# A four-layer graph network: inputs by lanes, packed weights, smaller first pieces, 64x64 filter tiles and new engine orders

## The chip, the cores and the metric

The kernel runs on the 8 cores of one Trainium2 chip. Each core has 16 of the 128 graphs and works alone. The time is the device time of the slowest core, in microseconds (us). PE is the matmul engine, ACT the activation engine, DVE the vector engine, POOL the second elementwise engine, and SP the engine that issues the transfers (DMAs) here.

## The reference

A batch of 128 graphs with 64 nodes of 128 features and a dense 64x64 adjacency goes through four residual layers, each ahead of it a layer norm and a ReLU:

```
h = relu(layernorm(x)); x = x + layer(h, adj)

layer 0: g[i,j,:] = exp(c * (e[i,j] - offsets)^2)            # 64 Gaussians of each pair
         Wf = (softplus(g @ W1.T + b1) - ln2) @ W2.T + b2    # pair -> 128 -> 128
         y[i] = sum_j (h @ Wa.T)[j] * Wf[i,j] * A[i,j]^2 ;  y = ssp(y @ Wd1.T + bd1) @ Wd2.T + bd2
layer 1: h = mobius_add(mobius_matvec(W, h), hyp_bias)       # in the Poincare ball
         x_loc[i,j] = logmap(h[i], h[j])
         att[i,j] = sigmoid(silu([x_self, x_loc] @ att_w1.T + b) @ att_w2.T + b)
         out = expmap(mlp([x_self, sum_j att * mask * x_loc]), h), then logmap0, silu, expmap0
layer 2: d^-1/2 adj d^-1/2 @ h @ W + b
layer 3: where(deg > 0, adj.T @ (h Ws) / max(deg, 1) + h Wr, 0), then [h, messages] @ W_upd
```

## The kernel before

All is float32. A tile is two graphs (128 nodes on the 128 partitions), so a core has 8 tiles; the tiles form groups of 4, 3 and 1.

Layer 0 goes over pairs. `load_adj` (L460) broadcasts the adjacency of a tile over 64 partitions a graph into one of three buffers G of 128x4096 (2.1 MB). ACT turns it in place, in two halves of 2048 columns, into the Gaussians: `squares` (L1008) and `gauss` (L1014, exp). Eight units a tile (64 in all) follow: PE's `filters` F (L740) multiplies by W1, a 64x128 weight tile for each of the two graphs, 512 pairs each, into `pre`; ACT's `softplus` E (L1022); PE's `messages` M (L752), two a unit, with 128x128 weights; DVE's `product` P (L1762) with the sender features; PE's `sums` S (L773) adds over senders, one for two units. The trace shows two records for each float32 matmul, so one filter is 4 records, a message 8, a sum 32. The start makes the sender features RF from x: layer norm on DVE and ACT, transposes (L956), products with Wa (L966, tiles of 128x64).

Layer 1 has four steps a tile, 32 in all: POOL's outer products `outer` O (L638) of the blocks a_by_i and a_by_j, PE's `inputs` I (L792), ACT's `silu` T (L1031), PE's `dots` D (L810, four column tiles of 128x32). The row loads R (L481 and L484, 16 DMAs a tile) bring h by pairs from DRAM.

Around them stand chains of small steps for each group g: a (lead: the end of layer 0 and the hyperbolic map, up to the group's h), b (pair: the values of pairs), c (mix: the attention sum, MLP and expmap), d (last: layers 2 and 3). On SP chain b has four steps: the store of hw (L499), of U (L503), the loads of vt (L509) and of a_by_j (L517), and c stores att (L525) and reads it back as f_pat (L531). M on SP loads the adjacency by nodes: its first step the rows (L544, L545), its second the blocks (L549, L551) for layers 2 and 3.

Nothing is scheduled: the table ORDER gives each engine a list of tokens (A, R, M, b0, c0 for SP, F, M, S, I, D and the chains for PE, ...), and `run` (L164) writes the program by taking the next step of each token in that order. An engine works its list from the front; a step that waits holds all behind it. For SP it reads

```
"A*4 M A*2 b0 R*2 b0*3 R*2 b1 M R b1*3 c0 R*2 b2 R c1 b2*3 c2 d0 d1 d2"
```

The first of b's four steps is the hw store. The table of ACT's functions is loaded again (L999, ACT_TABLE_LOAD) whenever the function asks for another set, as between exp and softplus.

## Time and profile before

| what | us |
|---|---|
| median of 3 runs | 479.98 |
| lowest and highest | 478.56, 499.21 |
| the profiled execution | 484.93 |
| its span on the slowest core (core 5 of 8) | 483.1 |
| spans of the other cores | 470.0 to 480.5 |

The span is the time from the first to the last instruction of one core; the 1.8 us between it and the execution's own time lie around it. The profile also shows how long each engine was busy in the span: PE 380.4 us, ACT 310.1, DVE 273.3, POOL 89.1. An engine counts as busy while an instruction of it runs; registers, semaphores and the issuing of transfers are not counted. A row "[3.55 <-DMA f_gauss]" says how long the engine stood idle ahead of the row and what it waited for last.

### The profile page before, as it was taken

The numbers are of one execution on the slowest core, as the hardware profiler recorded it, in microseconds if no ns is written. First come the engines' busy times: TensorE is split into PE (matmuls) and PEld (weight loads), VectorE is DVE, ScalarE is ACT, GpSimd is POOL, SyncE is SP. The second block draws the span as 40 slices with busy tenths as digits, with TensorE's granted clock in tenths as the row PEclk, the third lists the DMA queues.
The fourth block names the chain that finished last, engine by engine and source line by source line (L and its number), as shares of the span: only waits on it lengthen the run. The fifth ranks groups of instructions, "written<-read, shape, count | busy, mean of one in ns | idle before, by whom it ended". The sixth has DMA issues, their size and how long they took to land.

```text
span 483.1 us, 10581 instructions; the slowest of 8 cores (470.0 to 483.1 us)
## 1 busy us (share of the span) xinstructions
PE 380.4 (79%) x4048; PEld 266.8 (55%) x4048; DVE 273.3 (57%) x977; ACT 310.1 (64%) x403; POOL 89.1 (18%) x145
## 2 busy tenths in 40 slices
PE   0797999999999999999999879952898218745343
PEld 0565877877768786788678645421554006434231
DVE  4253433443534378867957662663738962876862
ACT  1877989894865959942734868883649834832321
POOL 4220010100000000011015434413423234012010
PEclk9998899999999999999999988985789857855555
DMA  8889453506425080005750262262650420000000
GB/s 170 129 185 214 91 113 66 110 3 130 90 65 111 3 174 3 1 3 129 96 73 2 39 97 44 78 120 66 102 69 3 88 56 5 24 3 22 1 16 5
DMA packets 38353, 33.78 MB, mean 70 GB/s; under 512 B 15136, under 2 KB 36768, under 8 KB 37152
## 3 DMA queue, kind: packets, MB, share of 16 engines
q1 hardware_dynamic: 38304, 33.11, 35.5%
q8 instruction: 32, 0.52, 0.5%
q14 instruction: 17, 0.14, 0.1%
HBM read 29.17 MB, written 3.67 MB: 68 GB/s over the span
## 4 chain that ended last, share of the span: by engine, by line
PE 45%; DMA 16%; ACT 11%; SPq 10%; DVE 10%; issue 8%; POOL 1%; DVEq 0%; ACTq 0%; POOLq 0%
PE PS L752 16%; DMA f_gauss<-in_adj 12%; PE PS L740 8%; PE PS L792 6%; SPq L447 4%; PE PS L773 3%; PE PS L810 3%; SPq L481 3%; PE PS L824 2%; ACT f_h L1031 2%; DVE f_small L1238 2%; SPq L484 2%; ACT L999 2%; PE PS L840 2%; ACT f_gauss L1008 2%
## 5 line engine op out<-in xcount | busy, mean ns | idle before, releaser
L1762 DVE TENSOR_TENSOR f_prod<-PS,f_rf 128x512 f32<-128x512 f32 x128 | 87.9, 690 | 93.1 <-PE PS L752 92.2
L752 PEld LDWEIGHTS PS<-w_W2T,f_h 128*128 128x128 f32 x1024 | 121.7, 194 | 28.5 <-issue 25.1
L752 PE MATMUL PS<-w_W2T,f_h 128*128 128x128 f32 x1024 | 133.4, 284 | 0.5 <-ACT f_h L1022 0.4
L1022 ACT ACTIVATE f_h<-PS,c_b 128x1024 f32<-128x1024 f32 x64 | 68.3, 1111 | 37.3 <-PE PS L740 37.1
L1031 ACT ACTIVATE f_h<-PS,c_att_b 128x1024 f32<-128x1024 f32 x64 | 67.9, 1109 | 23.2 <-PE PS L792 22.8
L740 PE MATMUL PS<-f_gauss,W1two 64*128 64x512 f32 x256 | 67.8, 638 | 5.2 <-ACT f_h L1022 3.5
L999 ACT ACT_TABLE_LOAD x46 | 59.0, 1283 | 0.8
L638 POOL TENSOR_TENSOR f_gauss<-a_by_i,a_by_j 128x256 f32<-128x256 f32 x64 | 39.2, 639 | 63.0 <-PE PS L792 35.1
L792 PE MATMUL PS<-f_gauss 32*128 32x128 f32 x768 | 33.4, 315 | 15.1 <-issue 9.4
L792 PEld LDWEIGHTS PS<-f_gauss 32*128 32x128 f32 x768 | 28.5, 215 | 29.8 <-issue 20.9
L810 PE MATMUL PS<-f_h,w2sel 128*32 128x512 f32 x256 | 38.2, 675 | 6.3 <-ACT f_h L1031 6.3
L1008 ACT ACTIVATE f_gauss<-f_gauss,c_off 128x2048 f32<-128x2048 f32 x16 | 31.4, 1997 | 9.6 <-DMA f_gauss<-in_adj 9.6
L740 PEld LDWEIGHTS PS<-f_gauss,W1two 64*128 64x128 f32 x256 | 21.7, 189 | 23.6 <-issue 14.6
L773 PE MATMUL PS<-f_prod,f_sel 128*32 128x128 f32 x1024 | 34.2, 275 | 0.0
L612 POOL COPY f_sel<-f_at 64x64 f32<-64x64 f32 x16 | 4.8, 300 | 154.8 <-PE PS L773 154.2
L773 PEld LDWEIGHTS PS<-f_prod,f_sel 128*32 128x32 f32 x1024 | 26.7, 110 | 7.2 <-issue 3.0
L1014 ACT ACTIVATE f_gauss<-f_gauss 128x2048 f32<-128x2048 f32 x16 | 30.0, 1906 | 0.1
L1238 DVE TENSOR_TENSOR b_small<-b_small 128x3 f32<-128x3 f32 (+7 forms) x111 | 20.2, 182 | 3.6
L1047 ACT ACTIVATE f_gauss<-PS 128x512 f32<-128x512 f32 (+2 forms) x15 | 6.8, 452 | 21.7 <-PE PS L818 14.1
L1238 DVE TENSOR_TENSOR f_small<-f_small 128x4 f32<-128x4 f32 (+2 forms) x105 | 18.7, 178 | 3.1 <-ACT f_small L1138 0.3
L818 PE MATMUL PS<-ident,f_gauss 128*128 128x128 f32 x16 | 4.4, 399 | 17.8 <-DVE f_gauss L1242 8.5
L1242 DVE SCALAR_TENSOR_TENSOR b_small<-b_small 128x3 f32<-128x3 f32 (+4 forms) x69 | 14.3, 207 | 2.3
(243 smaller groups left out, 416.0 us busy)
## 6 DMA issues: line engine op xcount, KB each, us to landing
f_gauss<-in_adj SPq DMA_DIRECT2D x14, 1024.0 KB, 12.5
f_gauss<-hw_d SPq DMA_DIRECT2D x96, 64.0 KB
f_gauss<-in_adj SPq DMA_DIRECT2D x4, 512.0 KB, 9.5
f_prod<-hw_d SPq DMA_DIRECT2D x32, 64.0 KB
att_d<-a_att SPq DMA_DIRECT2D x3, 256.0 KB, 2.1
x<-in_x SPq DMA_DIRECT2D x2, 256.0 KB, 3.7
f_at<-in_adjT SPq DMA_DIRECT2D x2, 256.0 KB, 10.9
hw_d<-b_xc SPq DMA_DIRECT2D x2, 256.0 KB, 2.4
```

What stands on the lines that cost most here:

```text
L638: GP.tensor_tensor(OUTER[s % OUTER_BUFS][:, j], by_i.unsqueeze(3).broadcast_to(shape), BY_J[:, 2 * k:2 * k + 2, tile, j, :].unsqueeze(2).b ...
L740: last = PE.matmul(pre(n)[:, graph, :], W1two[halves[graph], :], G[tile % G_BUFS][halves[graph], part * BANK:(part + 1) * BANK], start=Tru ...
L752: last = PE.matmul(post(m)[:, b_of * P:(b_of + 1) * P], H[n % H_BUFS][:, graph, b_of * P:(b_of + 1) * P], W["W2T"][:], start=True, stop=True)
L773: last = PE.matmul(to[rows_of(c)], SEL[tile % SEL_BUFS][:, graph, 4 * batch + 16 * half + b_of, :], PR[m % PR_BUFS][:, b_of, :], start=Fal ...
L792: last = PE.matmul(PS[:, (4 * s + c) % IN_BANKS, (2 * j + u) * P:(2 * j + u + 1) * P], ROWS[n][rows_of(c), 2 * k + u, j, :], OUTER[s % OUT ...
L810: last = PE.matmul(PS[part:part + 32, Z_BANK, :].rearrange("p (b x) -> p b x", b=2), w2sel[:, 32 - lane:64 - lane], SI[(2 * s + h) % SI_BU ...
L999: A.preload_act_table_set(name)
L1008: A.activation(half, half, ACT.Square, bias=cols["off"][:]).then_inc(s_diff, 1)
L1022: A.activation(H[n % H_BUFS][:], pre(n), ACT.Softplus, bias=cols["b1"][:]).then_inc(s_ssp, 1)
L1031: A.activation(SI[p % SI_BUFS], PS[:, first:first + 2, :].rearrange("p b n -> p (b n)"), ACT.Silu, bias=cols["att_b1"][:]).then_inc(s_silu, 1)
L1238: V.tensor_tensor(o, x, y, op).then_inc(*own.gives(*gives))
L1762: V.tensor_tensor(PR[m % PR_BUFS], post(m).rearrange("p (b f) -> p b f", b=4), rf, MU).then_inc(s_prod, 1)
```

## The change

- **Layouts.** The host gives x, adj and adjT by lanes (what a partition reads is contiguous), adjT also by rows, and takes the output by lanes. Fourteen weights and five columns go into three packs, one transfer each. The kernel issues 240 DMAs instead of 256.
- **Start.** The first adjacency comes in three pieces (of a quarter, a quarter and a half), each with its Square and exponential; the exponential's table is loaded first. x and the feature preparation (token X on PE and DVE, I on ACT) come in halves and stand in the tables, PE's first filter ahead of them; tile 1's load stands right behind the third piece, ahead of the other weights. The preparation's space moves from the products' buffer into the third G buffer, so the load of tile 2 waits for the features.
- **Filters.** Each 64x128 weight tile is split into two of 64x64.
- **Fewer small operations** on DVE: the mix chain 90 to 76 steps, of which three go to the end of the pair chain (50 to 51); the lead chain 78 to 73; norms and denominators are worked out from products that are there already.
- **New orders** on all five engines: layer 0 holds 54 runs of filters instead of 39, 82 of messages instead of 66 and 30 of sums instead of 31, since now mostly single filters alternate with messages. SP's second M stands behind the steps of chain b2. PE has an input step ahead of the two matmuls that end chain c1's attention MLP input (L917, L919 before; L972, L974 after).
- A function `keep_busy` with a token K is added; K does not occur in the table.

```diff
-        "A*4 M A*2 b0 R*2 b0*3 R*2 b1 M R b1*3 c0 R*2 b2 R c1 b2*3 c2 d0 d1 d2"),
+        "A L*2 M L*2 A*2 L A*4 b0*4 R*4 b1 R b1*3 c0 R*2 b2 R c1 b2*3 M c2 d0 d1 d2"),
...
+    def piece(tile, at):
+
+        pairs = G[tile % G_BUFS][:].rearrange("p (h q x) -> p h q x", h=2, x=BANK)
+        if tile:
+            return pairs[:, at]
+        return pairs[:, :, at] if at < 2 else pairs[:, :, 2:]
...
             if tile >= G_BUFS:
                 SP.wait_ge(s_pre, (tile - G_BUFS + 1) * PARTS)
+            elif tile == 2:
+                SP.wait_ge(i_rf, 4)
...
+        for half in range(2):
+            SP.dma_start(X[:, HALF_TILES[half]], d["x_in"][:, HALF_TILES[half], :]).then_inc(d_x[half], 16)
         load_first_adj(0)
         load("w1")
-        load("wa")
         load_first_adj(1)
         load("w2")
-        load("at")
-        load("hb")
-        load("bias")
-        load("mid")
-        load("att")
-        load_adj(1)
-        for to, src in later_weights:
-            SP.dma_start(to, src).then_inc(d_later, 16)
-        main = {"A": each(load_adj, range(2, TILES)), "R": each(load_rows, range(TILES)), "M": each(load_adjacency, ["rows", "blocks"])}
+        load_first_adj(2)
+        main = {"A": each(load_adj, range(1, TILES)), "L": each(load_weights, ["at", "bias", "hb", "att", 0]),
+                "R": each(load_rows, range(TILES)), "M": each(load_adjacency, ["rows", "blocks"])}
...
         def filters(n):
...
-            if s < 2:
-                PE.wait_ge(s_gauss, 2 * tile + s + 1)
+            if n in (0, 2, 4):
+                PE.wait_ge(s_gauss, 1 + n // 2)
+            if tile and s < 2:
+                PE.wait_ge(s_gauss, 2 * tile + s + 2)
             before(PE, s_ssp, n - 1)
             for graph in range(2):
-                last = PE.matmul(pre(n)[:, graph, :], W1two[halves[graph], :],
-                                 G[tile % G_BUFS][halves[graph], part * BANK:(part + 1) * BANK], start=True, stop=True)
+                for half in halves:
+                    last = PE.matmul(pre(n)[half, graph, :], W1two[halves[graph], half],
+                                     G[tile % G_BUFS][halves[graph], part * BANK:(part + 1) * BANK],
+                                     start=True, stop=True)
...
-        for c in (1, 3):
-            A.wait_ge(i_rf, c + 1)
-            A.activation(RFN[:, 4 * c:4 * c + 4], RF[c], ACT.Copy).then_inc(i_out_late, 1)
-        softplus(0)
-        softplus(1)
+        table("exp_and_others")
...
             stt(U[:, tiles_of(g)], pm, -1.0, pn, MU, MU, gives=(b["U"], g))
             yield
+            ts(sF("x2_1"), x2_all[:, tiles_of(g)], -1.0, MU, 1.0, AD)
+            ts(sF("lam"), sF("x2_1"), MIN_NORM, MA)
+            recip(sF("lam"), sF("lam"), gives=(b["lam"], g))
+            yield
...
-            tt(sF("n2"), sF("ch"), x2, MU)
-            yield
-            tt(sF("e1"), sF("cu"), sF("hu"), MU)
-            yield
-            stt(sF("n2"), sF("e1"), 2.0, sF("n2"), MU, AD)
-            yield
-            tt(sF("n2"), sF("n2"), sF("ch"), MU)
-            yield
-            tt(sF("e1"), sF("cu"), sF("cu"), MU)
-            yield
-            tt(sF("e1"), sF("e1"), sF("n1"), MU)
-            yield
-            tt(sF("n2"), sF("n2"), sF("e1"), AD)
-            yield
```

How the orders move instructions, at three places. First the start of ACT's program: L1008 and L1014 before, L1074 and L1080 after, are the squares and exponentials of the adjacency, L1022 and L1086 the softplus, f_prod (before) and the small f_gauss (after) the feature preparation. Before:

```order
L1187 ACT_TABLE_LOAD
L1187 ACTIVATE f_prod<-f_prod 128x1024
L1008 ACTIVATE f_gauss<-f_gauss,c_off 128x2048
L999 ACT_TABLE_LOAD
L1014 ACTIVATE f_gauss<-f_gauss 128x2048
L1192 ACTIVATE f_prod<-PS 128x1024
L1008 ACTIVATE f_gauss<-f_gauss,c_off 128x2048
L1014 ACTIVATE f_gauss<-f_gauss 128x2048
L1197 ACTIVATE f_rf<-PS 128x512 x2
L999 ACT_TABLE_LOAD
L1022 ACTIVATE f_h<-PS,c_b 128x1024 x2
```

After:

```order
L1064 ACT_TABLE_LOAD
L1256 ACTIVATE f_gauss<-f_gauss 128x512
L1074 ACTIVATE f_gauss<-f_gauss,c_off 128x2x512
L1080 ACTIVATE f_gauss<-f_gauss 128x2x512
L1074 ACTIVATE f_gauss<-f_gauss,c_off 128x2x512
L1080 ACTIVATE f_gauss<-f_gauss 128x2x512
L1256 ACTIVATE f_gauss<-f_gauss 128x512
L1064 ACT_TABLE_LOAD
L1086 ACTIVATE f_h<-PS,w_pack 128x1024
L1260 ACTIVATE f_gauss<-PS 128x512
```

The pieces are of 1024 columns (2x512) instead of 2048, two of them stand ahead of the first softplus, and only half of the feature preparation does.

Second, PE in layer 0, some way in: filters are L740 before and L782 after, messages L752 and L794, sums L773 and L817. Before:

```order
L752 MATMUL PS<-w_W2T,f_h 128x128 x12
L773 MATMUL PS<-f_prod,f_sel 32x128 x16
L752 MATMUL PS<-w_W2T,f_h 128x128 x8
L740 MATMUL PS<-f_gauss,W1two 128x512 x4
L752 MATMUL PS<-w_W2T,f_h 128x128 x8
L773 MATMUL PS<-f_prod,f_sel 32x128 x16
L752 MATMUL PS<-w_W2T,f_h 128x128 x8
L740 MATMUL PS<-f_gauss,W1two 128x512 x4
L752 MATMUL PS<-w_W2T,f_h 128x128 x4
```

After:

```order
L782 MATMUL PS<-f_gauss,w_pack 64x512 x4
L794 MATMUL PS<-w_pack,f_h 128x128 x4
L782 MATMUL PS<-f_gauss,w_pack 64x512 x4
L794 MATMUL PS<-w_pack,f_h 128x128 x8
L782 MATMUL PS<-f_gauss,w_pack 64x512 x4
L794 MATMUL PS<-w_pack,f_h 128x128 x8
L782 MATMUL PS<-f_gauss,w_pack 64x512 x4
L794 MATMUL PS<-w_pack,f_h 128x128 x4
L817 MATMUL PS<-f_prod,f_sel 32x128 x16
```

Two filters (four matmuls) stood in one run and now one filter (four smaller matmuls) does, between runs of one or two messages.

Third, the middle of layer 1. On SP, from the hw store of group 1 (L499 before, L534 after) on; L549 and L551 are the adjacency blocks, L481 and L484 the row loads of tile 4 (L516 and L519 after). Before:

```order
L499 DMA hw_d<-b_xc 128x3x128 x2
L499 DMA hw_d<-b_sq 128x3x128 x2
L549 DMA f_sel<-in_adjT 64x8x64 x2
L551 DMA f_sel<-in_adj 64x8x64 x2
L481 DMA f_gauss<-hw_d 16x8x128 x2
L484 DMA f_gauss<-hw_d 8x8x256 x2
L481 DMA f_gauss<-hw_d 16x8x128 x2
L484 DMA f_gauss<-hw_d 8x8x256 x2
```

After:

```order
L534 DMA hw_d<-b_xc 128x3x128 x2
L534 DMA hw_d<-b_sq 128x3x128 x2
L516 DMA f_gauss<-hw_d 16x8x128 x2
L519 DMA f_gauss<-hw_d 8x8x256 x2
L516 DMA f_gauss<-hw_d 16x8x128 x2
L519 DMA f_gauss<-hw_d 8x8x256 x2
```

The blocks are gone from between the store and the row loads. On ACT, around b_xc of group 2, the copy that its hw store waits for (a_att is what the att store of group 1 waits for; L1031 and L1095 are the silu). Before:

```order
L1047 ACTIVATE b_poy<-PS 128x64
L1031 ACTIVATE f_h<-PS,c_att_b 128x1024 x2
L1111 ACTIVATE b_xc<-PS 128x128
L1031 ACTIVATE f_h<-PS,c_att_b 128x1024 x2
L999 ACT_TABLE_LOAD
L1142 ACTIVATE f_small<-f_small 128x4
L999 ACT_TABLE_LOAD
L1040 ACTIVATE a_att<-PS,c_att_b 128x16x16 x2
```

After:

```order
L1095 ACTIVATE f_h<-PS,w_pack 128x1024
L1175 ACTIVATE b_xc<-PS 128x128
L1095 ACTIVATE f_h<-PS,w_pack 128x1024 x6
L1064 ACT_TABLE_LOAD
L1206 ACTIVATE f_small<-f_small 128x4
L1180 ACTIVATE b_py<-b_pa 128x64
L1181 ACTIVATE b_pm<-b_pm 128x64
L1064 ACT_TABLE_LOAD
L1104 ACTIVATE a_att<-PS,c_att_b 128x16x16 x2
```

The copy now has six silu behind it where it had two.

## Rows read from the trace of the kernel before

**Rows 1.** Windows, core 5: us, then busy us (x instructions) by engine, PE clock, DMA share, GB/s.
```profile
46.30:270.00 223.70, 222.69 (x2357) 171.03 (x2356) 123.43 (x284) 160.83 (x168) 19.03 (x32) 0.99 0.35 70
315.40:334.80 19.40, 5.47 (x27) 2.18 (x20) 10.60 (x41) 12.82 (x21) 2.57 (x5) 0.72 0.48 91
381.00:394.50 13.50, 0.90 (x3) 0.50 (x3) 9.20 (x42) 7.37 (x24) 5.18 (x6) 0.53 0.47 95
394.50:467.20 72.70, 42.16 (x270) 28.18 (x270) 49.97 (x269) 29.03 (x73) 13.17 (x20) 0.59 0.03 10
```

**Rows 2.** Timeline of the start: start, us, engine, line, op, out<-in, idle before.
```profile
12.12 2.00 ACT L1008 ACTIVATE f_gauss<-f_gauss,c_off 128x2048 f32<-128x2048 f32 x1 [2.81 <-DMA f_gauss<-in_adj]
...
17.48 2.08 PE L740 MATMUL PS<-f_gauss,W1two 64*128 64x512 f32 x4 [1.76 <-ACT f_gauss L1014]
...
19.49 5.62 PE L966 MATMUL PS<-w_WaT,f_prod 128*64 128x128 f32 x64
...
27.07 2.12 ACT L1022 ACTIVATE f_h<-PS,c_b 128x1024 f32<-128x1024 f32 x2
...
39.30 3.89 ACT L1008 ACTIVATE f_gauss<-f_gauss,c_off 128x2048 f32<-128x2048 f32 x2 [3.55 <-DMA f_gauss<-in_adj]
```

**Rows 3.** Timeline of ACT, 40 to 66 us.
```profile
54.09 1.28 ACT L999 ACT_TABLE_LOAD   x1
55.42 2.12 ACT L1022 ACTIVATE f_h<-PS,c_b 128x1024 f32<-128x1024 f32 x2
```

**Rows 4.** Chain of waits in layer 0: start us, us, what.
```profile
59.22 1.98 PE PS L752 x16
61.21 1.92 PE PS L740 x8
63.12 1.09 PE PS L752 x8
...
182.97 1.06 PE PS L740 x4
```

**Rows 5.** Chain of waits in layer 1, the dots.
```profile
301.80 1.00 PE PS L810 x8
```

**Rows 6.** Groups by line and form: PE's weight loads.
```profile
L740 PEld LDWEIGHTS PS<-f_gauss,W1two 64*128 64x128 f32 x256 | 21.7, 189 | 23.6 <-issue 14.6 <-ACT f_h L1022 5.4
...
L886 PEld LDWEIGHTS PS<-b_ht 128*64 128x64 f32 x32 | 1.2, 137 | 1.9 <-issue 1.9
```

**Rows 7.** Timeline of SP, 300 to 392 us.
```profile
311.94 1.40 SPq L549 DMA_DIRECT2D f_sel<-in_adjT  x2
...
314.76 2.18 SPq L481 DMA_DIRECT2D f_gauss<-hw_d  x2
...
323.63 0.94 SPq L503 DMA_DIRECT2D u_d<-n_u  x2
...
387.18 0.40 SPq L525 DMA_DIRECT2D att_d<-a_att  x1
```

**Rows 8.** Timeline of POOL, 330 to 410 us.
```profile
333.51 5.91 POOL L638 TENSOR_TENSOR f_gauss<-a_by_i,a_by_j 128x256 f32<-128x256 f32 x10 [11.93 <-DMA a_by_j<-u_d]
...
402.64 4.66 POOL L638 TENSOR_TENSOR f_gauss<-a_by_i,a_by_j 128x256 f32<-128x256 f32 x8 [5.68 <-DMA a_by_j<-u_d]
```

**Rows 9.** Timeline of ACT, 374 to 382 us.
```profile
375.48 2.12 ACT L1031 ACTIVATE f_h<-PS,c_att_b 128x1024 f32<-128x1024 f32 x2 [0.45 <-PE PS L792]
...
380.43 0.84 ACT L1040 ACTIVATE a_att<-PS,c_att_b 128x256 f32<-128x256 f32 x2
```

**Rows 10.** Timeline of DVE, 318 to 324 us.
```profile
320.57 0.64 DVE L1242 SCALAR_TENSOR_TENSOR n_u<-b_pm,b_pn 128x192 f32<-128x192 f32 x1
```

**Rows 11.** Chain of waits around the matmuls of chain c1.
```profile
403.27 1.28 PE PS L919 x2
404.55 1.67 PE PS L792 x32
```

**Rows 12.** Groups by line and form: DVE's small steps.
```profile
L1238 DVE TENSOR_TENSOR f_small<-f_small 128x3 f32<-128x3 f32 x35 | 6.4, 182 | 1.0
```

More of the change, by code:

```diff
@@ L154, in before, with times_of @@
             engine.wait_ge(*self.last)
+def times_of(engine, token):
+    turns = [turn.partition("*") for turn in ORDER[engine].split()]
+    return sum(int(times or 1) for name, _, times in turns if name == token)
 def each(step, items):
@@ L420, in write_program @@
+    PIECES = [(0, at) for at in range(3)] + [(tile, at) for tile in range(1, TILES) for at in range(2)]
     transfers = {
-        "w1": [(W1two[0:NG, :], t["W1T"]), (W1two[NG:P, :], t["W1T"]), (cols["b1"][:], column(t["L0_gnn_b1"]))],
+        "w1": [(packs[0][:], t["pack0"])],
         "hb": [(rows["hb"][:], across(t["L1_gnn_b_lin"]))],
-        "at": [(AT[rows_], t["adjT"].rearrange("b j i -> j b i")) for rows_ in halves],
-        "wa": [(W["WaT"][:], t["WaT"])],
-        "w2": [(W["W2T"][:], t["W2T"]), (rows["b2"][:], across(t["L0_gnn_b2"]))],
@@ L578, in then @@
             pool.before(GP)
+        then(GP.memset(less[:], -LN2), (i_less, 0))
         for graph in range(2):
@@ L813, in dots, with keep_busy @@
             last.then_inc(s_dot, 1)
+        def keep_busy():
+            before(PE, s_silu, 8 * TILES if reached[0] == 4 * TILES else 2 * reached[0] - 1)
+            if met[0]:
+                PE.wait_ge(s_ssp, met[0])
+            if reached[0]:
+                PE.wait_ge(s_prod, 2 * UNITS)
+            PE.matmul(PS[:, 4 * reached[0] % IN_BANKS, :], less[:], less[:].unsqueeze(1).broadcast_to([P, 4, P]),
+                      start=True, stop=True)
         def turn(n, g, src):
@@ new lines, in masks @@
+        def masks():
+            V.wait_ge(i_ident, 3)
+            own.before(V)
+            V.tensor_tensor(same[:], ident[:, 0:NODES], ident[:, NODES:P], AD).then_inc(*own.gives())
+            rsum(by_a[:], ident[:].rearrange("p (b a) -> p a b", a=A_BLOCK))
+            halves_of = ident[:].rearrange("p (b u m) -> p u m b", u=2, m=BLOCK)
+            rsum(by_m[:], halves_of[:, 0])
+            rsum(upper[:, 0:BLOCK], halves_of[:, 1])
+            rsum(upper[:, BLOCK:BLOCK + 1], upper[:, 0:BLOCK])
+            tt(by_m[:], by_m[:], upper[:, BLOCK:BLOCK + 1].broadcast_to([P, BLOCK]), AD, gives=(i_masks, 1))
```

334 lines of the change are left out of this document (181 added, 153 removed), and 49 rows, old and new, of the table ORDER.

## The prediction

> **What bounds the kernel now.** I read the busy time by stretch first. From 46.3 to 270 us PE is busy 222.69 of 223.70 us while ACT has 160.83 and DVE 123.43: the layer-0 stretch is bound by PE alone, and whatever it starts earlier, or holds less of, comes off its end one for one [rows 1]. After it PE is no longer the bound all the time. There are two holes: 315.4 to 334.8 with 5.47 us of PE, and 381 to 394.5 with 0.90; then 72.7 us from 394.5 on where no engine is full and DVE leads (49.97), the chains of small dependent steps of the groups 1 and 2 [rows 1]. So four kinds of place can pay: the start, PE's content in layer 0, the two holes, and the last chains.
>
> The timeline of the start shows a chain of waits, not work. The first Square waits for its half of the adjacency until 12.12, the first filter runs at 17.48, the first softplus only at 27.07, and at 39.30 ACT is held 3.55 us by the transfer of the next tile [rows 2]. Tile 1's first units (the ninth and on) then pass the softplus until 55.42 + 2.12 = 57.5 [rows 3].
>
> **The change part by part.** *Start.* Before the first Square, 0.52 MB of x and 1.05 MB of adjacency (half a tile) have to land, and it begins at 12.12 after a first issue at 0.74, which is 138 GB/s [rows 2]. After the change the first piece is a quarter, so 1.05 MB, landing about 0.74 + 7.6 = 8.4. Its Square and exponential are half of 2.00 and about 1.9, and the exponential's table is there: the first filter at some 10.5 instead of 17.48. ACT then has another piece (2 us), one copy (about 1) and a table load (1.28 as in [rows 3]) before the first softplus: about 17, where the page of before has 27.07 [rows 2]. The rest of the old start (transposes, feature products) is not gone; it is spread between messages, and its products of 5.62 us [rows 2] still cost PE, but now beside ACT's softplus. Lead at the first softplus: 10. It must survive until PE is the bound: five softplus stand ahead of 46.3, so the 223.7 us hold 59 units [rows 1], at most 3.8 each, and eight from 17 end at 47, where before the eighth ended at 57.5. Tile 1 is now asked for right behind the last piece, so 0.52 + 2.1 + 2.1 MB and weights at the same rate land near 36, and Square and exponential (4) make 40, before 47. So I take 10; bounds 5 (tile 1 lands at about 41 and ACT stands again as at 39.30) and 12 (faster transfers).
>
> *Switches.* In the chain two filters of one run take 1.92 and one takes 1.06, sixteen message records 1.98 and eight 1.09 [rows 4]. Both leave 0.2 that doesn't grow with the run: each time PE goes from one shape to another it pays 0.2. Read off the order, layer 0 has 39 runs of filters before and 54 after, 66 and 82 of messages, 31 and 30 of sums: 31 more, 31 x 0.2 = +6.2 us.
>
> *64x64 tiles.* A filter becomes four matmuls of half the width instead of two. If the four tiles run side by side, the streaming time stays 0.86. The row for the 128x32 tiles speaks for that: eight records of 512 columns, where the filter of 64x128 has four, end within 1.00 [rows 5], against 1.06 for the four [rows 4]. What may go down is the load ahead of a run: 189 ns for a 64x128 tile, 137 for the nearest row with 64 columns [rows 6]; 54 x 0.052 = -2.8. Bounds: 0, and all of the switch into a filter, 54 x 0.2 = -10.8. I take 2.8. So layer 0 ends 10 - 6.2 + 2.8 = 6.6 us earlier (from 5 - 6.2 = -1.2 to 12 - 6.2 + 10.8 = 16.6).
>
> The Trainium skill, "TensorE: Matmul & The Clock Gate", Part 3, says under "The mechanism" that a weight load overlaps with running matmuls only when its row group differs; two halves of the columns share their row group. The row of 1.00 disagrees for 32-wide columns and no row here shows 64-wide ones in pairs; by that rule the sum would rise by the price of the third rival.
>
> *First hole.* Here SP works through the queue: adjacency blocks from 311.94 to 314.76, then the row loads, then at once at 323.63 the store of U, and POOL has waited 11.93 us when a_by_j lands at 333.51 [rows 7, 8]. The change takes the blocks out (2.8) and moves each step of pair chain 1 on ACT one input earlier, two silu of 1.06 (2.1) [rows 9]. The queue would be free 4.9 earlier. U was written by 320.57 + 0.64 = 321.21 [rows 10], 2.4 before its store, and comes 2.1 earlier: 4.5 is what both allow. Bounds 0 and 4.9. The blocks' four issues now stand behind the store, vt and a_by_j of group 2; their first reader is the first product of chain d0, near 408, and they would be issued before 400, so I cost that at nothing (if the cover fails, 2.8).
>
> *Second hole.* The att store of chain c1 goes out at 387.18 [rows 7], though a_att was ready at 380.43 + 0.84 = 381.27 [rows 9]: it stands behind the sixteen issues of row load 7, which follow the store of group 2. ACT's copy that this store waits for has six silu behind it instead of two: four silu earlier, 4 x 1.06 = 4.2, within the 5.9 that the store waits. But PE's table now places an input step ahead of the two matmuls of c1 that began at 401.65. The outer products for it start only when a_by_j lands, at 402.64 [rows 8]. With all 4.2 earlier: 398.4, two products of 0.58, the input's 1.67 [rows 11], so the matmuls begin at 401.3 and end 2.9 later (1.62, as 403.27 is reached from 401.65, and 1.28) at 404.2; in the old order the two matmuls would end at 400.4 and the input at 402.0. Loss 2.2, so 4.2 - 2.2 = 2.0. Bounds: -3.9 (nothing gained, and the matmuls wait for the old a_by_j and the input: 402.64 + 1.2 + 1.7 - 401.65) and 4.2.
>
> *Small steps.* The mix chain has 14 fewer small steps (90 to 76), of which three go to the end of the pair chain. A step costs 182 ns and about 0.02 of issue [rows 12]: 0.2. Chains c1 and c2 stand in the 72.7 us, one behind the other: 2 x 14 x 0.2 = -5.6; c0 and the five steps off each lead chain lie beside PE work and give nothing. Bounds 0 and 5.6.
>
> The rest I cost at nothing: packed weights and by-lane layouts save 16 issues of SP in a stretch where SP has time once tile 1 is asked for, one table load less lies beside PE, and the changed orders on DVE and POOL in layer 0 lie beside a full PE.
>
> Sum: 6.6 + 4.5 + 2.0 + 5.6 = 18.7 off the profiled execution's 484.93 (span 483.1): 466.2. That execution is 4.95 above the median of 479.98, so I predict 461.3, say 461.
>
> **The rivals.** First, the second half gives nothing: each hole is filled by another wait (the last outer products, the sigmoid of the next group, DVE's other chain) and only 6.6 remain, 473.4. For it: in both holes two or three queues are late within a few us of each other. Against it: SP's rows show queue order as the cause. Second, it gives more: the switch into narrower tiles is nearly hidden and the lead is 12, 16.6 + 4.5 + 4.2 + 5.6 = 30.9, 449. For it: PE carries the whole of layer 0; against: switch costs are the same for shapes as different as filters and messages [rows 4]. Third, slower: the two column halves of a row half don't run side by side. Then eight records take 1.71 instead of 0.86, 64 x 0.855 = +54.7 on the bound engine, 516. It eats the gain from 18.7 / 64 = 0.29 us per filter, and makes it slower by 2% from 0.44. For it: the start's 128x64 tiles took 5.62 for 64 records [rows 2], no sign of two at a time, though on a slow clock; against: the 1.00 [rows 5].
>
> **How the numbers follow.** Forecast 0.62, first rival 0.17, second 0.14, third 0.07. The forecast's own range is 452 to 470, from moving its lead and wait terms to their bounds. The third, and half of the first, are what I leave out: 447 to 476. About 2% is what a measurement tells from no change: 470.4 and 489.6. Faster: 0.58 of the forecast, all of the second, a little of the first, 0.74; same 0.19; slower 0.07.
>
> **What would show it.** First softplus near 17 and the first input step of layer 1 some 6 us earlier; a single filter of at most 1.06 in the chain, two in a run at most 1.92; the store of U within 0.5 us of n_u; the att store of c1 within 1 us of a_att; c2's chain shorter by 2.8. A filter of 1.9 would make all of it wrong, and a PE that waits in layer 0 would make the first term wrong.

## The result, and the profile after

The changed kernel takes 489.65 us in the median of five runs against 479.49 for the kernel before on the same chip: a ratio of 1.016 with a 95% interval of 1.0108 to 1.0213. It is 1.6% slower. The prediction was 461, with 0.07 for slower. Both the direction and the size were wrong. In some executions the cores of one die, sometimes of both, run at a lower clock and take longer; ratios and means of cores leave these out, medians count them.

The two traces, milestone by milestone, as means over the 8 cores of each profiled execution ("forecast" is the term of the prediction):

| stretch | before | after | difference | forecast |
|---|---|---|---|---|
| ninth message of PE begins | 45.4 | 42.2 | -3.2 | -10 |
| first input step of layer 1 begins | 262.5 | 270.0 | +7.5 | -6.6 |
| from there to the att store of c1 | 116.3 | 111.0 | -5.3 | -8.7 (4.5 + 4.2) |
| att store of c1 to the last dots | 33.0 | 37.2 | +4.1 | +2.2 |
| last dots to the end | 64.3 | 61.9 | -2.4 | -5.6 |
| span, mean of the cores | 476.1 | 480.1 | +4.0 | -18.7 |

The slowest core decides. The cores' spans in the profiled execution of after (before: 470.0 to 483.1):

```profile
core 0: 485.1 us, clock 0.884
core 1: 474.8 us, clock 0.891
...
core 5: 477.2 us, clock 0.882
core 6: 486.0 us, clock 0.880
core 7: 486.7 us, clock 0.877
```

Three cores are some 9 us behind the others, of which 2.7 stand ahead of the ninth message. The busy time by stretch on core 7, the same stretch as the first of [rows 1]:

```profile
core 7: us, PE busy (x) PEld busy (x) DVE busy (x) ACT busy (x) POOL busy (x), PEclk, DMA share, GB/s
46.30:270.00 223.70, 220.61 (x2509) 160.60 (x2508) 119.76 (x276) 158.03 (x165) 17.15 (x30) 0.98 0.32 68
```

PE is still the bound of layer 0, but 3.1 us of it are now idle, and it holds 2509 matmul records where it held 2357.

**The start** (ACT and PE on core 7, against [rows 2]):

```profile
12.82 1.15 ACT L1074 ACTIVATE f_gauss<-f_gauss,c_off 128x1024 f32<-128x1024 f32 x1 [5.25 <-DMA f_gauss<-in_adj]
...
21.18 1.11 ACT L1086 ACTIVATE f_h<-PS,w_pack 128x1024 f32<-128x1024 f32 x1
```

```profile
15.20 3.69 PE L782 MATMUL PS<-f_gauss,w_pack 64*64 64x512 f32 x16 [15.20 <-ACT f_gauss L1080]
...
22.35 1.97 PE L794 MATMUL PS<-w_pack,f_h 128*128 128x128 f32 x8 [2.77 <-ACT f_h L1086]
...
26.07 1.97 PE L1038 MATMUL PS<-w_pack,f_gauss 128*64 128x128 f32 x32
```

The first piece holds half the bytes and still lands later than the half of before did (12.82 against 12.12). The first softplus came at 21.18, not at 17, and feature products (L1038) now stand between messages. The windows up to the first Square, of after on core 7 and of before on core 5, bear on why the piece is late:

```profile
0.00:12.80 12.80, 0.00 (x0) 0.00 (x0) 7.43 (x19) 1.91 (x2) 5.02 (x12) 1.00 0.82 98
```

```profile
0.00:12.10 12.10, 0.00 (x0) 0.00 (x0) 5.41 (x14) 2.34 (x2) 5.01 (x12) 1.00 0.82 170
```

The DMA engines are equally busy (0.82) and move 98 GB/s instead of 170. In the trace of after these bytes come mostly in packets of 2,048 bytes (527 of them, 0.29 us each in the mean); before, the adjacency came in packets of 8,192 bytes (171, 0.67 us each). By these times a packet of 2,048 bytes moves 7.1 KB in a microsecond and one of 8,192 bytes 12.2, which fits 98 and 170; no run changes the packets alone.

**The runs of layer 0** in the chain of waits of core 7, against [rows 4]:

```profile
60.73 1.09 PE PS L794 x8
61.82 1.02 PE PS L782 x8
62.84 1.98 PE PS L794 x16
...
162.54 1.88 PE PS L782 x16
```

A filter of four tiles takes 1.02 where one of two took 1.06, and two in a run 1.88 where they took 1.92; messages are unchanged. The load of a tile answers to [rows 6], from the groups by line:

```profile
L782 PEld LDWEIGHTS PS<-f_gauss,w_pack 64*64 64x64 f32 x512 | 14.8, 136 | 28.5 <-issue 22.9
```

**A stop that nobody had reckoned with.** In the chain of waits of core 7, PE stands in the middle of a run of sums:

```profile
171.62 1.67 PE PS L817 x56
173.29 3.09 issue
176.38 0.65 PE PS L817 x8
177.03 1.80 PE PS L927 x8
178.83 3.62 PE PS L794 x16
182.46 1.25 PE PS L782 x8
```

The run has 64 records; after 56 PE stands for 3.09 us with no semaphore, engine or transfer that it waits for ("issue"). Then sixteen message records take 3.62 us instead of 1.98. The windows around it, in the same columns, on core 7 and then on core 2, which has no stop:

```profile
166.00:170.00 4.00, 4.00 (x35) 3.02 (x34) 2.42 (x6) 3.97 (x10) 0.00 (x0) 1.00 1.12 233
170.00:174.00 4.00, 3.29 (x71) 2.99 (x70) 1.76 (x3) 3.97 (x4) 0.00 (x0) 1.00 1.08 225
174.00:178.00 4.00, 1.62 (x13) 1.23 (x13) 0.00 (x0) 1.58 (x9) 0.00 (x0) 0.76 0.02 4
178.00:182.00 4.00, 4.00 (x19) 4.00 (x20) 0.76 (x2) 0.00 (x0) 0.00 (x0) 0.50 0.02 4
182.00:186.00 4.00, 4.00 (x29) 1.89 (x28) 2.57 (x10) 2.21 (x2) 0.00 (x0) 0.89 0.00 0
```

```profile
166.00:170.00 4.00, 4.00 (x84) 3.68 (x83) 1.79 (x3) 3.97 (x4) 0.00 (x0) 1.00 1.03 213
170.00:174.00 4.00, 4.00 (x34) 3.07 (x34) 2.17 (x8) 2.11 (x10) 0.00 (x0) 1.00 0.04 8
```

On core 7 the granted clock falls with the stop to the lower level of 1.2 GHz (0.50) and is back at 0.89 four microseconds later. From message 65 to message 97 PE needs 60.6 to 60.8 us on the cores without a stop (1, 2, 4, 5) and 65.5 to 67.1 on 0, 6 and 7, so a stop costs 5 to 6. Core 3 has a shorter one (1.72 us), without the low clock.

What lies beside it is the load of the last adjacency tile, 2.1 MB:

```profile
163.62 1.09 SPq L495 DMA_DIRECT2D f_gauss<-in_adj  x2
```

While it runs, the DMA engines are full (shares of 1.12 and 1.08 in the windows), and PE's instructions come over them too: the page lists queue 8 of kind "instruction" with packets of 16,384 bytes. Their times around the load, and the instructions (matmuls, weight loads, semaphores) that PE had executed since the packet before when the late one began, worked out of the traces:

```
kernel, core    load issued    packet before    late packet    PE instructions between    stop
after 0         164.4          151.8            173.0          481                        3.1
after 6         166.0          153.4            174.8          481                        3.1
after 7         164.7          152.2            173.5          479                        3.1
after 3         161.5          149.0            169.0          418                        1.7
after 1         162.7          150.2            168.0          343                        none
after 2         160.8          148.6            165.6          319                        none
before 0        167.8          161.0            178.1          264                        none
before 5        171.2          164.5            181.6          263                        none
```

On the cores that stop, PE goes on 2.8 to 3.0 us after the late packet begins, and the four stop behind the same record of the program: PE has then executed 3515 instructions, as the trace records them, and 12 packets had begun ahead of the late one. Before the change a packet also waited 17 us, but PE took only some 15 instructions a microsecond from its buffer there and not 22. The change adds 256 matmul records and as many of weight loads, and puts the dense runs of sums (`S*2`, 64 records in 1.9 us) at this place.

**The end of layer 0**, chain of core 7:

```profile
271.72 1.01 PE PS L817 x32
272.73 2.54 issue
275.27 2.09 PE PS L836 x32
```

PE waits 2.5 us ahead of the first input step: the row loads stand on SP behind all four steps of pair chain 0 (b0*4 R*4; before: b0 R*2 b0*3).

**The holes of layer 1.** SP on core 7, against [rows 7], the att store and read of c1, and the store of U and a_by_j of group 2:

```profile
387.11 0.40 SPq L560 DMA_DIRECT2D att_d<-a_att  x1
393.30 2.50 SPq L566 DMA_DIRECT2D f_pat<-att_d  x4
395.85 1.05 SPq L538 DMA_DIRECT2D u_d<-n_u  x2
...
401.98 1.96 SPq L552 DMA_DIRECT2D a_by_j<-u_d  x4
```

ACT, against [rows 9], and the chain of waits around chain c1's two matmuls, against [rows 11]:

```profile
373.54 0.28 ACT L1175 ACTIVATE b_xc<-PS 128x128 f32<-128x128 f32 x1
...
383.93 0.84 ACT L1104 ACTIVATE a_att<-PS,c_att_b 128x256 f32<-128x256 f32 x2
```

```profile
402.16 1.62 PE PS L879 x6
403.78 2.99 issue
406.77 2.09 PE PS L836 x32
408.86 1.58 PE PS L972 x2
410.44 1.28 PE PS L974 x2
```

The att store stands 2.3 us behind a_att instead of 5.9. U's second store waits in SP's queue behind f_pat, as it did before, and a_by_j goes out at 401.98. The outer products begin at 405.48, 18.4 us behind the att store, where it was 15.5 (402.64 [rows 8] less 387.18 [rows 7]); on the mean core it is 17.9 instead of 16.8. PE waits 2.99 us for the input step that now stands ahead of the two matmuls.

### The profile page after: what moved, and what is told of

Read it like the earlier page. It is cut to its first block, busy times and chain, and to the rows that moved or that the text cites. A ratio compares the mean times of both kernels' runs of the same rounds, so it can differ in the third digit from the quotient of the medians.

```text
span 486.7 us, 11045 instructions; the slowest of 8 cores (474.8 to 486.7 us)
## 1 busy us (share of the span) xinstructions
PE 382.9 (79%) x4304; PEld 260.7 (54%) x4304; DVE 272.1 (56%) x940; ACT 309.7 (64%) x406; POOL 88.8 (18%) x145
## 3 DMA queue, kind: packets, MB, share of 16 engines
q1 hardware_dynamic: 31264, 33.11, 35.6%
## 4 chain that ended last, share of the span: by engine, by line
PE 64%; DVE 12%; ACT 7%; DMA 6%; issue 6%; SPq 4%; POOL 1%; DVEq 0%; POOLq 0%; ACTq 0%
PE PS L794 26%; PE PS L782 13%; PE PS L817 6%; PE PS L836 4%; PE PS L879 4%; DMA f_gauss<-in_adj 3%; ACT f_h L1095 2%; PE PS L895 2%; PE PS L855 2%; DMA f_prod<-hw_d 1%; SPq L516 1%; SPq L519 1%; DMA att_d<-a_att 1%; PE PS L873 1%; DVE f_small L1302 1%
## 5 line engine op out<-in xcount | busy, mean ns | idle before, releaser
L794 PEld LDWEIGHTS PS<-w_pack,f_h 128*128 128x128 f32 x1024 | 124.0, 195 | 43.7 <-issue 32.4
L794 PE MATMUL PS<-w_pack,f_h 128*128 128x128 f32 x1024 | 138.6, 286 | 3.1 <-ACT f_h L1086 2.8
L1086 ACT ACTIVATE f_h<-PS,w_pack 128x1024 f32<-128x1024 f32 x64 | 70.4, 1111 | 42.7 <-PE PS L782 39.4
L1095 ACT ACTIVATE f_h<-PS,w_pack 128x1024 f32<-128x1024 f32 x64 | 68.3, 1112 | 26.6 <-PE PS L836 25.0
L782 PE MATMUL PS<-f_gauss,w_pack 64*64 64x512 f32 x512 | 70.2, 634 | 15.2 <-ACT f_gauss L1080 15.2
L855 PE MATMUL PS<-f_h,w2sel 128*32 128x512 f32 x256 | 35.3, 633 | 5.2 <-ACT f_h L1095 5.1
L1074 ACT ACTIVATE f_gauss<-f_gauss,c_off 128x2048 f32<-128x2048 f32 (+1 forms) x17 | 32.1, 1896 | 8.7 <-DMA f_gauss<-in_adj 8.7
L817 PE MATMUL PS<-f_prod,f_sel 128*32 128x128 f32 x1024 | 34.4, 276 | 3.1 <-issue 3.1
L1080 ACT ACTIVATE f_gauss<-f_gauss 128x2048 f32<-128x2048 f32 (+1 forms) x17 | 30.4, 1807 | 0.2
L817 PEld LDWEIGHTS PS<-f_prod,f_sel 128*32 128x32 f32 x1024 | 26.8, 110 | 6.6 <-issue 4.1
L782 PEld LDWEIGHTS PS<-f_gauss,w_pack 64*64 64x64 f32 x512 | 14.8, 136 | 28.5 <-issue 22.9
L1111 ACT ACTIVATE f_gauss<-PS 128x512 f32<-128x512 f32 (+2 forms) x15 | 6.8, 451 | 25.5 <-PE PS L873 17.5
L1302 DVE TENSOR_TENSOR b_small<-b_small 128x3 f32<-128x3 f32 (+7 forms) x93 | 18.8, 202 | 2.8
L1306 DVE SCALAR_TENSOR_TENSOR b_small<-b_small 128x3 f32<-128x3 f32 (+4 forms) x72 | 14.1, 196 | 2.5
L873 PEld LDWEIGHTS PS<-ident,f_gauss 128*128 128x128 f32 x16 | 2.5, 191 | 23.2 <-DVE f_gauss L1306 12.2
## 6 DMA issues: line engine op xcount, KB each, us to landing
f_at<-in_adjT_rows SPq DMA_DIRECT2D x2, 256.0 KB, 18.4
```

What stands on the lines that cost most here:

```text
L782: last = PE.matmul(pre(n)[half, graph, :], W1two[halves[graph], half], G[tile % G_BUFS][halves[graph], part * BANK:(part + 1) * BANK], sta ...
L794: last = PE.matmul(post(m)[:, b_of * P:(b_of + 1) * P], H[n % H_BUFS][:, graph, b_of * P:(b_of + 1) * P], W["W2T"][:], start=True, stop=True)
L817: last = PE.matmul(to[rows_of(c)], SEL[tile % SEL_BUFS][:, graph, 4 * batch + 16 * half + b_of, :], PR[m % PR_BUFS][:, b_of, :], start=Fal ...
L855: last = PE.matmul(PS[part:part + 32, Z_BANK, :].rearrange("p (b x) -> p b x", b=2), w2sel[:, 32 - lane:64 - lane], SI[(2 * s + h) % SI_BU ...
L1074: A.activation(pairs, pairs, ACT.Square, bias=cols["off"][:]).then_inc(s_diff, 1)
L1080: A.activation(pairs, pairs, ACT.Exp, scale=COEFF).then_inc(s_gauss, 1)
```

## The experiments

The theory after the comparison, called the supply theory: the kernel is slower because PE's instructions come late during the last big load (5 us on some cores, so nearly always on the slowest one), because its work in layer 0 grew, and because the end of layer 0 and chain c1 have new waits. The rival: the new order of filters and messages alone makes it, and the stop is a bystander. Each ratio is to the kernel before, with its 95% interval; "mean core" is the mean span of a core (before: 475.1 to 475.9; after: 481.6).

| run | median us | ratio | mean core |
|---|---|---|---|
| late_load | 498.19 | 1.033 (1.026 to 1.040) | 490.0 |
| wide_filters | 486.51 | 1.011 (1.005 to 1.017) | 478.2 |
| merged_runs | 486.64 | 1.013 (1.008 to 1.018) | 478.7 |
| mlp_first | 487.64 | 1.012 (1.008 to 1.017) | 480.1 |
| late_one | 489.62 | 1.015 (1.004 to 1.025) | 480.9 |
| rows_early | 488.59 | 1.013 (1.004 to 1.023) | 482.1 |
| outer_together | 490.16 | 1.012 (0.997 to 1.027) | 480.2 |
| all_four | 483.51 | 1.000 (0.995 to 1.005) | 475.6 |
| mlp_path | 488.51 | 1.009 (1.002 to 1.015) | 478.9 |
| all_five | 477.80 | 0.990 (0.986 to 0.994) | 471.2 |
| load_in_halves | 490.77 | 1.012 (1.007 to 1.017) | 479.7 |
| before_64x64 | 481.15 | 0.993 (0.988 to 0.997) | 473.4 |

**late_load.** The last tile's load waits for three more units.

```diff
-                SP.wait_ge(s_pre, (tile - G_BUFS + 1) * PARTS)
+                SP.wait_ge(s_pre, (tile - G_BUFS + 1) * PARTS + (3 if tile == TILES - 1 else 0))
```

> The changed kernel with the last adjacency load (tile 7) held back by three filter units (about 11 us). Supply theory: in the changed kernel PE runs out of instructions on some cores, because the 16 KB refill of its instruction buffer waits behind the 2.1 MB of this load (gap of 3.1 us near 173, then some 5 us at the lower clock); held back, the load falls between two refills: no gap over 1.5 us in the sums on any core, and about 8 us less, 481 to 482. Work theory: the time went up because PE has more to do in layer 0 and the gap only happens to lie on the slowest core: 488 to 490.

The stop at 173 was gone on all 8 cores, and a longer one came: ACT's and PE's timeline on core 0.

```profile
186.44 2.00 ACT L1074 ACTIVATE f_gauss<-f_gauss,c_off 128x2048 f32<-128x2048 f32 x1 [11.23 <-DMA f_gauss<-in_adj]
```

```profile
194.14 1.98 PE L782 MATMUL PS<-f_gauss,w_pack 64*64 64x512 f32 x8 [10.03 <-ACT f_h L1086]
```

The Square of the late tile stands ahead of softplus in ACT's list, so PE waited for softplus 9.8 to 11.2 us on all cores. That the stop in the sums goes when the load is moved is shown; its price could not be read from this run.

**wide_filters.** The filters' tiles are 64x128 again, all else as after the change.

```diff
-                for half in halves:
-                    last = PE.matmul(pre(n)[half, graph, :], W1two[halves[graph], half],
-                                     G[tile % G_BUFS][halves[graph], part * BANK:(part + 1) * BANK],
-                                     start=True, stop=True)
+                last = PE.matmul(pre(n)[:, graph, :], W1two[halves[graph], :],
+                                 G[tile % G_BUFS][halves[graph], part * BANK:(part + 1) * BANK],
+                                 start=True, stop=True)
```

> The changed kernel with the filter's weight tiles undivided (64x128 again), all else as changed. Supply theory: 512 fewer instruction records for PE in layer 0, so the supply lasts over the load: no gap, -8, while each of 54 filter runs costs 1.06 instead of 1.02 (+2.2): 483 to 484. Work theory: only the loads count, +2.2: 491 to 492.

The stop in the sums was gone on all 8 cores. The same place in the chain of waits of core 3:

```profile
174.59 1.88 PE PS L816 x64
176.47 0.98 PE PS L926 x8
```

The late packet is as late as before (21.8 to 23.6 us behind the one ahead of it, more than on the cores that stopped), and PE executes as many instructions in that time, 459 to 490. What differs is the place in the program at which the fetched instructions end. Core 6 shows it:

```profile
177.48 0.42 PE PS L793 x2
177.90 0.57 issue
178.47 0.83 PE PS L793 x6
```

PE stands 0.57 us here, and goes on 2.8 us after its late packet has begun. It has executed 3259 instructions, with 11 packets begun ahead of the late one: one packet and exactly 256 instructions fewer than at the 3515 of the stops after the change, and at 3515 stand also all the stops in the sums of the runs below. So a packet holds 256 instructions, and PE stops because it has none left. At the 56th record of the sums PE has executed 3183 here, 76 short of the end, and spends the time until the packet lands on messages and a filter. Part of the cure is thus where the end falls, not the smaller number as such.

The filters themselves cost 1.9 us more (71.9 against 70.0 us of PE on the mean core), and still the mean core is 3.4 us faster. The intervals of the two ratios overlap (1.005 to 1.017 here, 1.011 to 1.021 for the changed kernel), and most of the loss stays: the stop is the smaller part of it.

**merged_runs.** Fourteen filters are moved up to the one ahead of them: 166 runs of filters, messages and sums became 141. One line of PE's table:

```diff
-        "F X M F X*2 M F M X M*2 F*2 X F M X M X M W M F W S*2 M F M F M*2 F M*2 F M S M F M*2 S M F M*2 F*2 M*2 S "
+        "F X M F X*2 M F M X M*2 F*2 X F M X M X M W M F W S*2 M F*2 M*3 F*2 M*3 S M F*2 M*2 S M*3 F*2 M*2 S F M*2 S "
```

> The changed kernel with fourteen filters of layer 0 moved up behind the filter before them, so that 25 runs fewer of one shape follow each other on PE. If a change of shape costs 0.2 us: -5.0 in layer 0 on every core (last message 5 us earlier), 484 to 485 where the gap stays. If PE's extra time in layer 0 has another cause: 489 to 490.

Filters took 1.4 us less, messages hardly changed, and on cores without a stop the time from the ninth message to the first input step went from 225.5 to 223.1 and 224.8 us: about a third of the 5 that 25 runs at 0.2 would give. Six of the 8 cores still stopped (1.4 to 2.2 us), again behind the 56th record of the same run of sums, and the other two had a packet at 163.9 and 164.8. Why the messages kept their time is open.

**mlp_first.** Chain c1's two matmuls go ahead of the input step again, on PE alone.

```diff
-        "I D c0 I D*2 I b2 D b2*2 I b2 D I D I D*2 c1*2 c1 I c1 I c1 D d0 I d0 D I D*2 d0*2 d0 c2 d0*2 c2 c2*3 d1*2 "
+        "I D c0 I D*2 I b2 D b2*2 I b2 D I D I D*2 c1*4 I c1 I D d0 I d0 D I D*2 d0*2 d0 c2 d0*2 c2 c2*3 d1*2 "
```

> The changed kernel with the two matmuls of chain c1 put back ahead of the input step on PE, as before. If they hold up the end as charged (PE waits 2.99 us for a_by_j and then runs the input step, 4.4 in all): from the attention read-back of group 1 to the end 84.5 instead of 88.9 us, 485 to 486. If the path there runs over PE's other work or the chain of group 2: unchanged, 489 to 490.

From the 29th input step to the last dots it took 16.2 or 19.4 us, not 13.9: ACT's copy of the matmuls' result stood behind a silu in ACT's own list. Undoing the order on one engine gave nothing there.

**late_one.** As late_load, but one unit instead of three.

> The changed kernel with the load of tile 7 held by one filter unit only (about 4 us). Held by three, the gap of 3.1 us in the sums was gone on all eight cores, but PE stood 10 to 11 us near 184 because ACT's Square of tile 7 stood in its queue before the load had landed. Supply theory: one unit lets the refill go out ahead of the load, and the load lands before ACT asks for it: no gap over 1.5 us in layer 0 on any core, the mean span of a core 3 to 4 us lower, the time 482 to 484. If the refill comes late whatever the load does: gaps as before, 488 to 490.

Six of the 8 cores still stopped (2.3 to 3.6 us). On the two that did not (1 and 4) a packet had begun at 162.5 and 163.5, just with the load, instead of in its middle.

**rows_early.** The row loads of layer 1 stand ahead of the rest of pair chain 0 on SP.

```diff
-        "A L*2 M L*2 A*2 L A*4 b0*4 R*4 b1 R b1*3 c0 R*2 b2 R c1 b2*3 M c2 d0 d1 d2"),
+        "A L*2 M L*2 A*2 L A*4 b0 R*2 b0*3 R*2 b1 R b1*3 c0 R*2 b2 R c1 b2*3 M c2 d0 d1 d2"),
```

> The changed kernel with SP's row loads of tiles 0 and 1 put back between the first and the second step of chain b0. If the wait of 2.2 to 3.0 us between the last sums and the first input step is for these rows: that wait is gone and all behind it comes 2 to 3 us earlier, 486 to 487. If the first input step waits for the outer products: unchanged.

The wait at the end of layer 0 was gone on all cores, and given back at once: from the first input step to the end it took 214.9 us on the mean core, where after the change it took 210.0 (208.6 and 207.7 in wide_filters and merged_runs, whose layer 1 is the same). In all_five, which has this order too, it was not given back (207.1).

**outer_together.** POOL does the last four outer products of a group without the steps of chain d0 between them.

```diff
-        "b2*2 c0 b2 c1*2 O d0 O*2 d0 O b2 c1 d0 c1 c2 d1*2 c2*2 d1 c2 d2*3"),
+        "b2*2 c0 b2 c1*2 O*4 d0*2 b2 c1 d0 c1 c2 d1*2 c2*2 d1 c2 d2*3"),
```

> The changed kernel with POOL's four last outer products in one run, ahead of the two steps of chain d0 that stand among them. From the last dots to the end every core takes 61.9 us, so what ends the kernel goes through the dots of tile 7. If the d0 steps between the outer products hold them up: from the att store of group 1 to the last dots 34 instead of 37.2 us, 486 to 487. If they are held by ACT or by a_by_j alone: 37, 489 to 490.

The four came within 4.0 us instead of 7.0, and the path from the att store to the last dots stayed at 37.4. So POOL was not what the last input steps wait for; this theory fell.

**all_four.** wide_filters, merged_runs, rows_early, mlp_first and outer_together in one kernel.

> The changed kernel with undivided filters, merged runs, the rows early, the two matmuls of c1 first and the outer products in one run. If the causes add up: no gap, layer 0 some 2 us shorter than with undivided filters alone, 2 to 3 less at its end and 3 less before the last dots: a mean span near 471 and a time of 477 to 479, under the kernel before. If the waits fill again: 482 to 485.

It is as fast as the kernel before, and the one run so far whose ratio lies clear below the changed kernel's. The causes do not add up in full: the mean core is at 475.6, not near 471.

**mlp_path.** mlp_first, with ACT's copy moved ahead of the silu as well.

```diff
-        "b2 Z c0*3 d0 c1*3 T c1 T*2 c1 d0 T*3 c1 d0 T*2 c1 Z d0*2 c1*2 d0 c1 c2 d1 c2*4 d1 c2 d1*2 c2 d1*2 c2*3 "
+        "b2 Z c0*3 d0 c1*4 T*3 c1 d0 T*3 c1 d0 T*2 c1 Z d0*2 c1*2 d0 c1 c2 d1 c2*4 d1 c2 d1*2 c2 d1*2 c2*3 "
```

> The changed kernel with c1's two matmuls ahead of the input step on PE and, this time, ACT's copy of their result ahead of the silu of that step too, as before the change. With PE's order alone the copy stood behind the silu, so the bias matmuls behind it held the next input step. If these two places are what lengthened the stretch from the first input step of tile 7 to its last dots: 13.9 instead of 17.5 us on every core, mean span 3 to 4 lower, 485 to 486. If not: 16 to 17.5, 488 to 490.

With both engines turned, the att store to the last dots came down a little, from 37.2 to 35.8 us; before the change it was 33.0. It took order on two engines to get a third of it back. The stretch from the first input step of tile 7 to its last dots came down further, from 17.5 to about 15 us (before: 13.9).

**all_five.** all_four with this order on ACT.

> The kernel of the run with undivided filters, merged runs, early rows, c1's matmuls first and outer products in one run (that one took as long as the kernel before), with ACT's copy put ahead of the silu as well. If the 3.6 us add up: 476, about 0.8% under the kernel before. If the end moves to the chain of group 1 instead: 479 to 481.

This version beats both kernels: 1.0% under the kernel before, and 2.6% under the changed one by the two ratios. The mean core is 4.4 us under that of all_four, where the same order on ACT gave 1.2 between mlp_first and mlp_path; why it gives more here is open. Its windows and chain on core 7, against [rows 1] and [rows 4]:

```profile
46.30:270.00 223.70, 222.59 (x2352) 168.14 (x2343) 123.96 (x290) 160.32 (x168) 18.34 (x32) 1.00 0.35 74
```

```profile
161.46 1.92 PE PS L780 x8
...
165.79 1.06 PE PS L780 x4
...
175.38 1.91 PE PS L780 x7
177.29 0.21 issue
```

PE is full again at the full clock. The 0.21 us of "issue" stands 2.4 us behind the start of the late packet (174.9), behind instruction 3259 as in wide_filters: PE gets there just ahead of the packet, and on the other seven cores just after it. The margin is thin. The first input step begins at 264.4 on the mean core and the rest takes 207.1 (before: 262.5 and 213.6); the att store to the last dots is 35.6.

**load_in_halves.** The last tile comes in two halves, the second one a unit later.

```diff
+            cuts = [slice(0, PAIRS)] if tile < TILES - 1 else [slice(0, PAIRS // 2), slice(PAIRS // 2, PAIRS)]
+            for n, cut in enumerate(cuts):
+                if n:
+                    SP.wait_ge(s_pre, (tile - G_BUFS + 1) * PARTS + 1)
...
-                A.wait_ge(s_adj[tile % G_BUFS], (tile // G_BUFS + 1) * 32)
+                A.wait_ge(s_adj[tile % G_BUFS], (tile // G_BUFS + 1) * 32 + (32 if tile == TILES - 1 else 0))
```

> The changed kernel with the load of tile 7 in two halves, the second asked for one filter unit after the first; ACT needs both at the same time as before. Supply theory: PE's refill goes out between the halves, no gap over 1.5 us in the sums on any core, mean span 3 to 4 lower, 483 to 485. If the refill is late for another reason than the queue of this load: gaps as before, 488 to 490.

Five cores still stopped (1.4 to 2.8 us), with their packets at 171 to 174; the other three had one at 165.8, 165.9 and 168.6. A shorter load does not by itself let the packet in earlier; this remedy fell.

**before_64x64.** The kernel before, with 64x64 filter tiles alone.

```diff
-                last = PE.matmul(pre(n)[:, graph, :], W1two[halves[graph], :],
-                                 G[tile % G_BUFS][halves[graph], part * BANK:(part + 1) * BANK], start=True, stop=True)
+                for half in halves:
+                    last = PE.matmul(pre(n)[half, graph, :], W1two[halves[graph], half],
+                                     G[tile % G_BUFS][halves[graph], part * BANK:(part + 1) * BANK], start=True, stop=True)
```

> The kernel before with one part of the change alone, the filters in 64x64 tiles. If only the load ahead of a run counts: 37 runs shorter by 0.04, 1.5 us less, 478 to 480 against 480 of the kernel before. If the doubled number of instructions costs through PE's supply: a gap of PE in layer 0 on some cores while an adjacency load runs, 482 to 487.

Faster by 0.7%: the filters took 65.2 us of PE instead of 66.9 on the mean core, and no stop at the last load (310 to 359 instructions between the two packets, where the stops after the change had 418 to 481). So the tiles are not bad in themselves; of these kernels only those with them and the new order together stop in the sums. One caution comes from this run: its layer 1 is the code of before, and yet the time from the first input step to the end is 211.1 us on the mean core instead of 213.6. That much of the -3.5 that the changed kernel gains there can be mere shift of the transfers against the engines.

## Why the prediction was wrong, step by step

The first input step of layer 1 came 7.5 us later on the mean core, where 6.6 earlier was forecast: 14.1 us apart. Of these the start has 6.8 (3.2 won instead of 10), work that moved behind the ninth message some 2, the wait for the rows at the layer's end 2.5, and PE's stop 2.3. The last two had no term in the prediction.

- **The lead at the start (10).** This step failed. "About 17" for the first softplus was 21.18, since the first piece did not land at 8.4 but at 12.8: the rate of 138 GB/s was taken over from the old start, and up to the first Square the new one moved 98 GB/s with the DMA engines just as busy. The larger mistake is what the lead was counted on. It was read from ACT's first softplus, which did come 5.6 us earlier on the mean core (20.2 instead of 25.8). But PE sets the end of layer 0, and its idle time until the ninth message only went from 18.8 to 17.5 us. The ninth message came 3.2 earlier; the other 1.9 of it is work that no longer stands ahead, mainly a sum (1.3) and weight products (about 1), which moved behind it into the stretch where PE is full. The prediction let the feature products "still cost PE, but now beside ACT's softplus" and charged nothing for them: all 64 records are still ahead of the ninth message, now between messages on PE's own path (26.07 on core 7).
- **Switches (+6.2) and tiles (-2.8).** The net of +3.4 was about right: from the ninth message on, on the cores without a stop, messages took 118.4 us instead of 116.3 and filters 56.8 instead of 55.8, together +3.1. Each of the two terms was too large. The tiles gave 1.7 us where they came alone (before_64x64), and cost 1.9 where they were taken back (wide_filters). That leaves about 5 for the switches, and merged_runs got a third of what 25 runs should give, so 0.2 for each change of shape is not shown. The new runs are 30 (15 of filters, 16 of messages, one of sums fewer), not 31. The load of a tile is 136 ns as the nearest row said, the tiles do run side by side (1.02), and the third rival, eight records at 1.71, did not happen. The Trainium skill, "TensorE: Matmul & The Clock Gate", Part 3, "The mechanism", says that a weight load overlaps with running matmuls only where the row group differs; taken over to the two column halves, as the prediction did, this would have made the filter about 1.9, and the row of 1.02 decides against it.
- **What PE executes.** No step of the prediction counted instructions. With 512 more of them in layer 0 and a dense run at the last big load, PE stopped on 4 of 8 cores, on three of them for 3.1 us and then 2 to 3 more on the lower clock. The first input step is at 266.9 on the cores without a stop and at 275.1 on the three with a long one, part of which they had lost already before it. The Trainium skill, "Runtime: NRT & Kernel Launch", "Instruction fetch mechanics", says that instructions are refilled in blocks of 16 KiB, 256 instructions, and that crossing a block is mostly hidden. The trace agrees with the size and the number (16,384 bytes; 3515 and 3259); on these four cores the refill is not hidden, since a block came 19.9 to 21.4 us after the one ahead of it.
- **The sign "a PE that waits in layer 0 would make the first term wrong".** It waits at the stop and 1.9 to 2.8 us at the layer's end, where SP's new order brings the rows late (rows_early takes this wait away). The wait was in the order, and the prediction has no term for it.
- **The first hole (-4.5).** The size came out, in part by luck. On the mean core U's store of group 1 stands 49.9 us behind the first input step instead of 54.4, which is 4.5 earlier, and 0.03 us behind n_u instead of 1.2, as the prediction's sign asked. So the queue gave 1.2; the other 3.3 stand ahead of it, in the hw store of group 1 (36.3 instead of 39.6), and before_64x64, whose layer 1 is that of before, has 2.4 of them (37.2).
- **The second hole (-4.2 + 2.2).** The att store is no longer far behind a_att (1.7 us on the mean core instead of 4.8, where the prediction's sign asked for 1), and together with the first hole 5.3 of 8.7 us arrived. The loss behind it was mis-sized: 4.1 instead of 2.2. The outer products of tile 7 come 4.1 us earlier behind the first input step, as assumed, but counted from the att store 1.1 later, and the two matmuls of c1 end at 23.9 us from it instead of 18.7. With the old order on PE and ACT (mlp_path) they end at 20.3, and the last dots begin at 35.8 instead of 37.2 (before: 33.0). So the order has 1.4 of the loss, and the later outer products and the dots behind the last input step have the rest; why the latter take longer is open.
- **Small steps (-5.6).** Half: the last dots to the end takes 61.6 to 62.0 us on every core and took 64.3. This is near the 2.8 charged for chain c2 alone; that c1's steps lie beside the wait for a_by_j fits, but no run shows it.

Of the three rivals the first (473, the second half gives nothing) was nearest for the second half, but none had layer 0 later. How much each cause weighs is settled only in part. That the stop comes from late instructions during the load is shown by the packets, by the two stopping places 256 instructions apart, and by late_load. The rival of the experiments is right in part: without the stop wide_filters still loses 1.1%. That the four remaining edits together with the wide tiles undo the loss is shown by all_four; single ones moved the time by less than 1%, and their intervals overlap with the changed kernel's. No run changes the start, the largest part, which is read from the traces alone. Open are why a packet goes early on some cores and late on others with the same program, and how much of the second half's gain belongs to the change.

## What to carry to other kernels

An earlier first instruction is no lead: count the idle time of the engine that bounds the stretch, and add in full whatever work moves into the stretch where it is full. Count instructions as well as their time, and look where the instruction packets stand against the big loads: here PE, executing densely beside a long load, ran dry, and since the slowest of 8 cores is the time, a stop on three of them was in it. When an order is turned on one engine, turn its partner's too: here PE alone gave nothing, and PE with ACT 1.4 us.

## What the runs showed of the hardware that was not expected

- PE's instruction packets (16,384 bytes, 1.0 to 1.4 us each around the stop) begin up to 23.6 us apart while a load of 2.1 MB fills the DMA engines, and PE goes on 2.8 to 3.0 us after the start of the late one on the cores that stop. The place of the stop is the same record on all four cores, and it moves by 256 instructions when one packet fewer has begun.
- On core 7 a PE that stood 3.1 us was granted 0.50 in the window of 4 us after it, and 0.89 in the next; sixteen message records took 3.62 us instead of 1.98.
- Four 64x64 tiles with 512 columns each, of two row halves and two column halves, end within 1.02 us, less than two 64x128 tiles (1.06).
